# Sorting the rows of two expert groups into shared tiles

**Profiler page.** One profiled execution on the slowest core, in us unless ns is written; L12 is line 12 of the kernel. 1 busy time (PEld: TensorE's weight loads), 2 busy tenths in 40 slices (PEclk: granted clock), 3 DMA queues, 4 the chain that ended last, 5 costly groups with the idle time before them and its releaser, 6 DMA issues.

```text
span 940.6 us, 15866 instructions
## 1 busy us (share of the span) xinstructions
PE 827.4 (88%) x4850; PEld 626.1 (67%) x4850; DVE 547.1 (58%) x1900; ACT 572.5 (61%) x1335; POOL 526.7 (56%) x648
## 2 busy tenths in 40 slices
PE   7979999998999998999988688987999986986993
PEld 6659678678857777577766356756758743855772
DVE  5476768777756565687647246595695551371113
ACT  4797777869866775876657236743764642451451
POOL 4048438377417775347864725646667664446453
PEclk9988989999999998999999879999999997999997
DMA  9920000011001112000132103202311421141323
GB/s 300 413 103 2 1 0 2 1 44 38 23 13 46 29 50 76 12 24 27 47 112 60 48 24 103 57 24 68 99 43 51 136 60 42 44 129 49 101 81 115
DMA packets 55651, 63.49 MB, mean 67 GB/s; under 512 B 7483, under 2 KB 47419, under 8 KB 55355
## 3 DMA queue, kind: packets, MB, share of 16 engines
q1 hardware_dynamic: 45299, 41.21, 14.4%
q0 software_dynamic: 9984, 20.60, 6.7%
q10 hardware_dynamic: 288, 0.67, 0.2%
HBM read 27.53 MB, written 34.92 MB: 66 GB/s over the span
## 4 chain that ended last, share of the span: by engine, by line
PE 45%; DVE 17%; POOL 9%; ACT 9%; issue 8%; another core or an unknown queue 6%; DMA 6%; SPq 0%; DVEq 0%; POOLq 0%; ACTq 0%
PE psum L530 7%; PE psum L801 6%; PE psum L821 5%; PE psum L750 4%; POOL sorted_x L1719 3%; PE psum L735 3%; PE psum L740 2%; DMA c_ys<-sent_y 2%; PE psum L610 2%; POOL sent_y L1729 2%; PE psum L525 2%; PE psum L679 2%; DMA sent_y<-e_y,e_sx 2%; DVE m_cv L1033 2%
## 5 line engine op out<-in xcount | busy, mean ns | idle before, releaser
L1729 POOL DMA_INDIRECT sent_y<-e_y,e_sx x184 | 182.7, 993 | 144.8 <-ACT e_y L1558 99.6
L1719 POOL DMA_INDIRECT sorted_x<-g_xn,r_slot x128 | 128.3, 1002 | 38.9 <-issue 32.6
L801 PE MATMUL psum<-gu_w,e_sx 128*128 x368 | 129.9, 476 | 8.5 <-issue 3.4
L821 PE MATMUL psum<-d_w,e_h 88*128 x736 | 103.2, 286 | 22.1 <-issue 10.6
L821 PEld LDWEIGHTS psum<-d_w,e_h 88*128 88x128 f32 x736 | 92.8, 197 | 41.1 <-issue 40.0
L1253 DVE TENSOR_TENSOR e_h<-e_h,psum 128x352 f32<-128x352 f32 x96 | 47.4, 502 | 110.1 <-ACT e_h L1550 90.2
L1558 ACT ACTIVATE e_y<-psum,e_sx 128x128 f32<-128x128 f32 x184 | 57.6, 364 | 84.2 <-PE psum L821 45.8
L801 PEld LDWEIGHTS psum<-gu_w,e_sx 128*128 128x128 f32 x368 | 64.1, 194 | 35.6 <-issue 16.5
L1376 ACT ACTIVATE e_h<-psum 88x512 f32<-88x512 f32 x96 | 53.8, 572 | 54.5 <-remote 25.7
L1550 ACT ACTIVATE e_h<-psum 128x352 f32<-128x352 f32 x96 | 42.8, 450 | 58.3 <-PE psum L801 37.2
L530 PE MATMUL psum<-w_ffn,e_h 128*88 128x128 f32 x368 | 56.7, 280 | 13.8 <-issue 9.9
(11 more groups left out here) (240 smaller groups left out, 1923.0 us busy)
## 6 DMA issues: line engine op xcount, KB each, us to landing
e_sx<-sorted_x SPq DMA_DIRECT2D x88, 130.0 KB
sorted_x<-c_ys SPq DMA_DIRECT2D x8, 975.0 KB, 19.7
c_ys<-sent_y SPq DMA_DIRECT2D x14, 512.0 KB
sorted_x<-c_ys SPq DMA_DIRECT2D x8, 520.0 KB, 18.9
sent_y<-e_y,e_sx POOLq DMA_INDIRECT x184
xs<-in_x SPq DMA_DIRECT2D x8, 256.0 KB, 7.5
sorted_x<-g_xn,r_slot POOLq DMA_INDIRECT x128
out<-xs SPq DMA_DIRECT2D x7, 256.0 KB
```

The source lines that it names most:

```text
L801: last = e.matmul(two.banks[j].tile[:, 0:2 * IEXP], e_xT[k % SXS][:, j, :], gu_w[:, bass.ds(which[j] * (2 * IEXP), 2 * IEXP)], start=True, ...
L821: last = e.matmul(bank.tile[:, j * P:(j + 1) * P], e_hT[s][0:IHALF, (2 * j + c) * P:(2 * j + c + 1) * P], d_w[:, bass.ds(which[j] * (2 * D ...
L1719: e.indirect_dma_start(out=sorted_x[g], out_offset=bass.IndirectOffsetOnAxis(ap=r_slot[n][:, k, t:t + 1], axis=0), in_=rows[:, j, :], in_o ...
L1729: e.indirect_dma_start(out=sent_y[g], out_offset=bass.IndirectOffsetOnAxis(ap=e_sx[k % SXS][:, j, DM:DM + 1].bitcast(U32), axis=0), in_=e_ ...
```

**Timings so far.**

| | before |
|---|---|
| median of 3 runs | 939.51 us (934.62 to 944.34) |
| profiled execution, its own time | 942.0 us |
| its span in the profile | 940.6 us |
| granted TensorE clock, mean | 0.954 |
| TensorE matmuls (PE) | 827.4 us busy, 88% |
| weight loads (PEld) | 626.1 us, 67% |
| VectorE (DVE) | 547.1 us, 58% |
| ScalarE (ACT) | 572.5 us, 61% |
| GpSimd (POOL) | 526.7 us, 56% |
| chain that ended last | PE 45%, DVE 17%, POOL 9%, ACT 9%, issue 8% |

**Task.**

```
x = x + 0.5 * L0_ffn(layernorm(x));  x = x + L0_attn(layernorm(x))    # LoRA experts; Mamba2
x = x + 0.5 * L0_ffn(layernorm(x));  x = x + 0.5 * L1_ffn(layernorm(x))
x = x + L1_attn(layernorm(x))        # sums over all tokens of a sequence
x = x + 0.5 * L1_ffn(layernorm(x))

def L1_ffn(x):
    logits = x @ gate_w.T;  scores = softmax(logits)
    _, topk_ids = top_k(scores, 2)
    w = scores * one_hot(topk_ids, 8).sum(axis=1)
    g, u = split(einsum('nh,eih->nei', x, experts_gate_up), 176)
    out = einsum('neh,ne->nh', einsum('nei,ehi->neh', silu(g) * u, experts_down), w)
    shared = silu(x @ shared_gate_w.T) * (x @ shared_up_w.T) @ shared_down_w.T
    return out + sigmoid(x @ shared_expert_gate_w.T) * shared
```

**Patch.** Groups are chained by twos. The front group of a chain has only 8 tiles computed right after its scatter (the least number that its rows can fill whole, made even); its other rows lie in each expert's last, open tile. The back group's rows first fill the open tiles, and then open new ones behind them. A chain has at most 39 tiles, of which 31 are computed after the back group's scatter. A block's results are loaded once its whole chain has been sent. The back group's `sort` compares each tile with three rows of edges where one was compared before, and both sorts have more small operations. All tables of ranks have new values, and the builder's model of a signal's delay has a new term (`behind`).

```
-MAXT = [(TOPK * n * P + E1 * (P - 1)) // P for n in NT]
-PAIRS = [-(-n // 2) for n in MAXT]
+CHAINS = ((0, 1), (2, 3), (4, 5), (6, 7))
+MAXT = [(TOPK * n * P + E1 * (P - 1)) // P for n in CHAIN_NT]
+FULL = [-(-(TOPK * n * P - E1 * (P - 1)) // P) // 2 * 2 for n in NT]
+SLOT0 = [FULL[g - 1] if BACK[g] else 0 for g in GROUPS]
+SLOTS = [FULL[g] if FRONT[g] else MAXT[CHAIN_OF[g]] - SLOT0[g] for g in GROUPS]
+PAIRS = [-(-n // 2) for n in SLOTS]
...
+        def reused(g):
+            return scattered(g - 2) if g >= 2 else []
...
-                on.wait_ge("c_add", START[max(g - 1, 0)])
+                for signal in reused(g):
+                    on.wait_ge(*signal)
...
             def sort(g):
+                if FRONT[g]:
+                    own(e.scalar_tensor_tensor(left, tiles, -float(P), total, ALU.mult, ALU.add))
+                    own(e.tensor_scalar(start, tiles, float(P), None, ALU.mult))
...
+                elif BACK[g]:
+                    own(e.tensor_scalar(start, left, -1.0, 1.0, ALU.mult, ALU.add))
+                    own(e.scalar_tensor_tensor(offs, opened, float(P), left, ALU.mult, ALU.add))
...
+                    own(e.tensor_tensor(past, ranks, among(start, nt), ALU.is_gt))
+                    own(e.tensor_tensor(past, past, among(gap, nt), ALU.mult))
+                    own(e.scalar_tensor_tensor(past, past, float(P), ranks, ALU.mult, ALU.add))
...
-                w4 = ee[:, 0:maxt * E1].rearrange("p (i e) -> p i e", e=E1)
+                edges = r_edges[:, 0:(3 if BACK[g] else 1) * E1]
+                k = edges.shape[1]
+                w4 = ee[:, 0:slots * k].rearrange("p (i e) -> p i e", e=k)
...
-                e.dma_start(e_sx[k % SXS][:, 0:m, :], tiled(sorted_x[g], 2 * t, m)).then_inc(*S.up(f"sx{k % SXS}", 16))
+                e.dma_start(e_sx[k % SXS][:, 0:m, :], tiled(sorted_x[CHAIN_OF[g]], SLOT0[g] + 2 * t, m)).then_inc(*S.up(f"sx{k % SXS}", 16))
...
-                g = GROUP_OF[i]
-                j0, k = (i - START[g]) * TILES_PER_BLOCK + t0, PAIR0[g + 1]
+                c = CHAIN_OF[GROUP_OF[i]]
+                j0, k = (i - START[CHAINS[c][0]]) * TILES_PER_BLOCK + t0, PAIR0[CHAINS[c][-1] + 1]
```

More of the change, by code:

```diff
@@ L58 @@
 NT = [n * TILES_PER_BLOCK for n in SIZES]
-MAXT = [(TOPK * n * P + E1 * (P - 1)) // P for n in NT]
-PAIRS = [-(-n // 2) for n in MAXT]
+CHAINS = ((0, 1), (2, 3), (4, 5), (6, 7))
+CHAIN_OF = [c for c, groups in enumerate(CHAINS) for _ in groups]
+FRONT = [len(CHAINS[CHAIN_OF[g]]) == 2 and g == CHAINS[CHAIN_OF[g]][0] for g in GROUPS]
+BACK = [len(CHAINS[CHAIN_OF[g]]) == 2 and g == CHAINS[CHAIN_OF[g]][1] for g in GROUPS]
+CHAIN_NT = [sum(NT[g] for g in groups) for groups in CHAINS]
+TILE0 = [NT[g - 1] if BACK[g] else 0 for g in GROUPS]
+MAXT = [(TOPK * n * P + E1 * (P - 1)) // P for n in CHAIN_NT]
[3 more added lines that the diff above has]
+PAIRS = [-(-n // 2) for n in SLOTS]
 PAIR0 = [0, *accumulate(PAIRS)]
 PAIR_OF = [(g, t) for g in GROUPS for t in range(PAIRS[g])]
-MOST_NT, MOST_T = max(NT), max(MAXT)
+MOST_NT, MOST_T, MOST_SLOTS, MOST_PLACES = max(NT), max(MAXT), max(SLOTS), max(CHAIN_NT)
+MOST_EDGES = max((3 if BACK[g] else 1) * E1 * SLOTS[g] for g in GROUPS)
 SXS = 6
@@ L82 @@
 SCAN_W = (HEADS, HEADS, HEADS, DINNER // P, DINNER // P * DM, P, P)
-GATES_W = (E1, GATES, E1 * E1, MOST_NT, MOST_T, TOPK * MOST_NT, EMPTY_ROWS, SCH * SCW, SCH * SCW, SCH * DM)
+GATES_W = (E1, GATES, E1 * E1, MOST_NT, MOST_T, TOPK * MOST_PLACES, EMPTY_ROWS, SCH * SCW, SCH * SCW, SCH * DM)
 ATTN_W = (AHEADS, QKV, QKV, DM, DM)
@@ L87 @@
 ATANH = [2.0 / (2 * k + 1) for k in range(8)]
[L91 to L94, removed]
+FIRST = [-2394.14, 1603.65, 56.38, 1949.74, -1944.1, 921.02, 370.75, 1815.22]
+AGAIN = [1729.19, -412.92, -303.59, -4031.94, -1477.6, 465.49, 157.4, 556.22]
+MAMBA = [-2100.8, -853.26, 885.63, 417.69, -544.44, -55.0, 1317.21, -1616.74]
+CHUNK_AT = [631.88, 604.41, 1095.18, -140.49, -344.05, -478.87, 453.44, -2038.68]
 GAP = 4.9
@@ L97 @@
 FOLD_AT = 35.0
[L98 to L106, removed]
+FINISH = [-1348.25, 667.02, 1048.19, 532.99, -2194.3, 234.14, -1698.52, -1040.73]
+GATED = [-417.13, -53.54, -2530.1, -1243.41, -601.49, -775.75, 1242.27, -216.68, -2225.95, 1734.26, 2115.54, 612.53, 172.27, -84.88, -705.58, 898.93]
+SORTED = [-750.53, -454.48, 1121.68, -873.13, 1450.36, -342.82, -1472.77, 1160.02]
+PAIRED = [369.09, 1116.78, -195.23, -741.29, 798.25, -1467.92, 234.92, 2053.16]
+PACE = [0.66, 64.58, 9.82, 71.03, -25.74, 0.54, 162.44, 72.21]
+SENDS = [-147.97, 1797.86, 2000.73, -22.36, 986.18, 1486.32, 572.79, 2690.39]
+COMBINED = [-3308.0, 401.84, -870.88, 2303.23, 1965.69, 2421.06, 1327.59, 3420.15, 1450.79, -3374.5, 15.94, 26.38, 2946.51, 2097.25, -1585.71, 1165.16]
+KV = [1951.08, 1640.69, -177.93, 1111.29, 732.67, -205.83, 1541.83, 466.21]
+SECOND = [-651.07, -1025.91, 436.05, 498.72, 382.48, 1109.85, -529.68, 952.65]
 TAPPED_BY = [sum(len(TAPPED[k // BLK_PER_BATCH]) for k in range(b)) for b in range(NBLK + 1)]
@@ L140 @@
 ROWS, UNDER_WAY = 1.6, 4
+LAG, FEW, MANY = 0.8, 3, 5
 LOADED = 200.0
@@ L150, in __init__, with behind @@
         self.late, self.since, self.filled = LATENCY, 0.0, 0
+        self.moved = []
     def up(self, name, by=1, late=None):
         self.step[name] = by
+        if late:
+            self.moved.append(self.now)
         self.times[name].append(self.now + (late or (self.late if by == 1 else TRANSFER)))
         return self.sems[name], by
+    def behind(self):
+        under_way = sum(self.now - 5.0 < t < self.now + 1.0 for t in self.moved)
+        return LAG * max(0, min(under_way, MANY) - FEW)
     def when(self, name, value):
@@ L279, in weave @@
             signals.now = free[name]
+            signals.late += signals.behind()
         if not course.go_on():
@@ L412, in build @@
         r_slot = ring("r_slot", [P, TOPK, MOST_NT], dt=U32)
-        r_expert = ring("r_expert", [P, MOST_T], dt=I32)
+        r_expert = ring("r_expert", [P, MOST_SLOTS], dt=I32)
         r_before = sb("r_before", [P, 2, (MOST_NT + 1) * E1], BF16)
         r_rank = sb("r_rank", [P, MOST_NT * E1])
-        r_e = sb("r_e", [P, 4, E1])
-        r_ee = sb("r_ee", [P, max(MOST_NT, E1, MOST_T) * E1])
-        r_st = sb("r_st", [P, 3, max(TOPK * MOST_NT, MOST_T)])
+        r_e = sb("r_e", [P, 7, E1])
+        r_edges = sb("r_edges", [P, 3 * E1])
+        r_ee = sb("r_ee", [P, max(MOST_NT * E1, E1 * E1, MOST_EDGES)])
+        r_st = sb("r_st", [P, 4, max(TOPK * MOST_NT, MOST_SLOTS)])
         e_sx = ring("e_sx", [P, 2, SENT], SXS)
@@ L439, in build @@
         o_di = ring("o_di", [P, 2, 2, AHEADS])
-        sorted_x = [nc.dram_tensor(f"sorted_x{g}", [MAXT[g] * P, SENT], F32, kind="Internal").ap() for g in GROUPS]
-        sent_y = [nc.dram_tensor(f"sent_y{g}", [SPARE + TOPK * NT[g] * P, DM], F32, kind="Internal").ap() for g in GROUPS]
+        sorted_x = [nc.dram_tensor(f"sorted_x{c}", [n * P, SENT], F32, kind="Internal").ap() for c, n in enumerate(MAXT)]
+        sent_y = [nc.dram_tensor(f"sent_y{c}", [SPARE + TOPK * n * P, DM], F32, kind="Internal").ap() for c, n in enumerate(CHAIN_NT)]
         x_tiles = d["x"].rearrange("(t p) c -> p t c", p=P)
@@ L446, in build @@
         carried = lambda k: k - -(-k // (SEQ // P))
-        pair_tiles = lambda g, t: min(2, MAXT[g] - 2 * t)
+        pair_tiles = lambda g, t: min(2, SLOTS[g] - 2 * t)
         def blk(b):
@@ L718, in gates @@
                 yield (T + 5.5, 0.8, ("bank", 1), ("w_gates", 16), ("g_xT", i + 1), ("s_res", i - 1),
-                       ("c_add", START[max(GROUP_OF[i] - 1, 0)]), ("r_rank", GROUP_OF[i] - 1))
+                       *reused(GROUP_OF[i]), ("r_rank", GROUP_OF[i] - 1))
                 bank = banks.take(("g_logits", i))
@@ L1114, in gates @@
                 shift(g_ln[s], "g_shift")
-                yield (T + 6.6, 2.67, ("g_logits", i + 1), ("w_gates", 16), ("c_add", START[max(g - 1, 0)]), ("r_rank", g - 1), ("g_exp", i - 1))
+                yield (T + 6.6, 2.67, ("g_logits", i + 1), ("w_gates", 16), *reused(g), ("r_rank", g - 1), ("g_exp", i - 1))
                 logits = banks.tile("g_logits", i)[:, 0:4 * GATES].rearrange("p (j e) -> p j e", e=GATES)
@@ L1180, in sort @@
             def sort(g):
-                T, n, nt, maxt = SORTED[g], g % 2, NT[g], MAXT[g]
+                T, n, nt, slots, slot0 = SORTED[g], g % 2, NT[g], SLOTS[g], SLOT0[g]
                 before, rank, ee, st = r_before, r_rank, r_ee, r_st
-                total, tiles, base, offs = (r_e[:, k, :] for k in range(4))
+                total, tiles, base, offs, start, gap, left = (r_e[:, k, :] for k in range(7))
+                full, opened, filled = (r_edges[:, k * E1:(k + 1) * E1] for k in range(3))
                 last_of = lambda ap, n: ap.unsqueeze(2).broadcast_to([P, ap.shape[1], n])
@@ L1204, in sort @@
                 v.then_inc(*S.up("r_before"))
-                yield T + 3.0, 4.15, ("r_rank", g + 1), ("e_down", PAIR0[max(g - 1, 0)])
```

(85 more changed lines are left out.)

**Predicted.** TensorE was taken to bound the stretches where the experts run. From 939.5 us, 30 were taken off for the first three chains, the last chain came out even and 8 were given back: 917 us, between 894 and 940.

**After the run.** The edit cost 3.7% of the run time.

The changed kernel takes 969.91 us (median of 10 runs, 965.97 to 976.38) where the kernel before takes 938.41 us beside it (median of 10, 928.2 to 946.45): a ratio of 1.0366, with a 95% interval of 1.0324 to 1.0407. The changed kernel is slower by 3.7%, although it computes 156 expert tiles instead of 184.

What follows compares the result with a forecast made beforehand.

Steps and rivals of the forecast that it cites:

- 28 tiles are 50 us of matmuls: All experts' matmuls: tiles go from 184 to 156, at 1.77 us of TensorE each, which removes 50 us.
- About 30 us of the first three chains' 37: First three chains: 21 tiles, 37 us, leave where TensorE is nearly full; about 30 us counted as gained.
- The tail: Behind the last scatter: 31 tiles run where 23 did, 13 us more; two more blocks' results, about 5 us more.
- The last chain: Groups 6 and 7: 7 tiles fewer, last scatter 18 us earlier, but 13 and 5 us more at the end; even.
- About 8 us were to be given back: Across the kernel: later, bunched attention, fewer ready tiles at the second scatter's wait and more small sort operations cost 8 us.
- The way to the other side: At four chain joins TensorE runs dry, some 15 us each: 60 us against 50 saved, 950 us; slower had chance 0.14.

Runs made afterwards that it cites:

- run 26: No label of a run: words of "let ready experts run 26 us sooner", group 1's first tiles evicted at 361 us instead of 387 with one rank changed.

**Why the prediction was wrong.**

It forecast 917 us, faster by 22, within 894 to 940, and gave 0.14 to a kernel slower by over 1%. Measured were 969.91 us, slower by 31 (ratio 1.0366, 1.0324 to 1.0407).

The main cause: the order of the work that came with the change, not the chaining. With the same chains and the same 156 tiles, but all tables of ranks searched anew, the kernel took 906.92 us where the kernel before took 960.37 on the same chip (ratio 0.9451). With a second draw of the search it took 937.4 against 961.32 (0.9785). Both are faster than the kernel before, and even their plain times lie 63 and 33 us under the 969.91 of the changed kernel, on chips on which the kernel before is slower.

How the order loses the time is shown only in part. The changed kernel's first loss is plain: the second group's experts, whose loads are issued at 325 us, finish their first tile at 387 and the last of 31 at 509, and the results of the whole first sequence, which the chaining makes wait for both groups, are added from 517 us on instead of 369 to 497. With that one group's rank alone changed, so that its experts run as soon as they can, the kernel took 959.82 us against 961.32 (ratio 0.9992). That is 35 us back by the ratios and 10 by the plain medians, since the changed kernel was not run on that chip. But the gain is not carried along this path: the last scatter ended at 870.1 us for 861.7, and the time behind it was shorter, 89.7 us for 98.4.

Point by point:

- "28 tiles are 50 us of matmuls": right in size. The experts' four groups fell by 45.5 us, at somewhat longer means (488 for 476 ns for gate and up; the granted clock was 0.946 for 0.954 on the whole).
- The new tables of ranks were given no term at all: this is the step that failed. They turned out to be the largest term. Two other sets of tables for the same chained kernel took 906.92 and 937.4 us, 86 and 55 us under the changed kernel by the ratios (63 and 33 by the plain medians), and one number in the tables is worth 10 to 35.
- About 30 us of the first three chains' 37 were counted, as TensorE is nearly full there: this took the order for as good as the old one. A busy share near 0.9 was read as work that can't wait, and it was assumed that the rest closes up behind the tiles taken away. In this order it did not. TensorE was busy for 827.4 us before and 827.8 after, because matmuls on ones, which the builder puts where it expects a wait, rose from 57.0 to 110.5 us. They are a sign of the loss and no measure of it: the kernel with one rank changed was not slower with 116.9. Up to the last scatter the kernel gained 5 us (867.0 to 861.7) where 40 had been counted (30 of three chains, 18 of the last, 8 given back).
- The tail, the time behind the last scatter, was to grow by 13 us for 8 tiles and by 5 for two more blocks: the sign held. It grew from 73.6 to 98.4 us, by 25 instead of 18. The counts were wrong: 32 tiles ran there before and 37 after, not 23 and 31, as the group before the last is not done when the last is scattered. So it was 5 tiles more and not 8, and they don't explain the 25 us. With the last chain undone 46 tiles ran there, in 110.8 us; with one rank changed 31 tiles took 89.7 us, where the kernel before took 73.6 for 32. The order sets this time too.
- The last chain was to come out even: with it alone undone the ratio fell from 1.0366 to 1.022, 14 us, but the plain median rose from 969.91 to 978.72. In the traces nothing came back: from the last scatter before that chain (group 5's) to the end it took 246.1 us for 241.8. So this step may well have held; the runs leave it between nothing and 14 us.
- About 8 us were to be given back, as attention waits for a whole chain and its blocks come at once: the wait is there, but what it cost was not isolated. From 594 to 724 us VectorE carried the attention of both sequences (busy 107 of 130 us) while 2 expert tiles ran where 30 had run before. How many of the 31 us that stretch holds is open, and the fastest run (the first searched order) has such a stretch of 73 us as well. In the Trainium skill, "Perfetto Trace Analysis", section "Optimization Strategy", it is said that where a kernel has stretches with different limits, interleaving them may help. The run with one rank changed, in which 29 tiles run from 594 to 724 us, fits that, but no run tests it alone.
- The way to the other side that it named, TensorE running dry at every join, 950 us, had the right sign. Its mechanism, a loss that the structure makes in whatever order, did not hold. With every group alone and tables searched with the same effort the kernel was at 0.9928 and 0.9892, above both chained ones (0.9451 and 0.9785). So chaining is likely worth something like the 22 us forecast when the order fits it; the pairs of draws give 10 to 45. That the guess for the structure may have been near is no success of the forecast, which was for this kernel with its order.

What stays open: by what path one rank gives back its 10 to 35 us, as the early gain is gone by the last scatter, and what the builder's new term for a signal's delay costs or gives, which every run keeps. Also open is why two searches of the same effort end 31 us apart on the chip.

**What to carry to other kernels.**

When a change comes with a new order of the whole program, price the two apart. An engine that looks full may be full of filling, so subtract the matmuls that only keep it busy before you call a stretch bound by it. And where results now wait for a larger batch, look first at when the last member of that batch is run: here one rank, which let ready experts run 26 us sooner, moved the first results by 68 us. Then follow such a gain to the end before you put the result down to it: here it was gone by the last scatter, and the end moved for another reason. And run the changed kernel itself beside every variant of it, on the same chip.

**What the runs showed of the hardware.**

The kernel before took 938.41 us beside the changed kernel, and 960.37 and 961.32 us beside the runs on two chips, 2.4% apart with the same program. So times from different chips can't be set side by side without the kernel before. Nor may such a difference be one factor for every program: in one execution each, the order of the changed kernel was 1.1% later at 718 us on a chip on which the median of the kernel before was 2.3% longer, though executions of one kernel differ by as much as 1%. The granted clock in the changed kernel was 0.90 from 387 to 510 us, with TensorE busy for 102 of 123 us, where it was 1.00 before with 112 of 123 busy. That 0.90 is a mean of stretches at full speed, 2.4 GHz, such as 450 to 470 us (TensorE busy throughout), and of stretches partly at 1.2 GHz, such as 420 to 430 us (clock 0.66, TensorE busy for 6.0 of 10 us).
